# Local attention: from blocks of 64 queries and 96 keys to blocks of 32 and 64, one transpose for two heads, and another order of the steps

## The chip, the cores and the metric

The kernel runs on one core of one Trainium2 chip. The metric is the device time of one execution in microseconds (us); lower is better.

## The reference

The input is a sequence of 2048 rows of 128 numbers. Four sublayers follow each other: softmax attention, a stack of six layers, linear attention, and the same stack again. Each layer of a stack is a local attention of 16 heads of 64 numbers with a window of 32, and a feed-forward part with a gate. The change touches the local attention alone:

```python
bk2, bv2 = (look(bk), look(bv))
mask = (it < jb) | (it > jb + w) | (jb == -1)
sim = jnp.einsum('bhwie,bhwje->bhwij', bq, bk2) * QK_SCALE
sim = jnp.where(mask, -jnp.finfo(sim.dtype).max, sim)
attn = jax.nn.softmax(sim, -1)
out = jnp.einsum('bhwij,bhwje->bhwie', attn, bv2)
```

A query sees the 33 keys from 32 before it to itself. `look` joins a window of 32 keys with the one ahead of it, so 32 queries need 64 keys.

## The kernel before

`local_stack` runs twice, with names that begin with f_ and g_. It loops over six layers. In each layer, the attention goes over 16 tiles of 128 rows: three tiles written out, five rounds of a loop with two tiles each, three written out, and two or three more that only drain what is still under way, beside the first groups of the feed-forward part. There is no scheduler: each engine runs its own program in the order in which it is written, and semaphores tie the programs together. The helper `upto` gives the count to wait for.

A tile has four steps, c = 0 to 3. Step number n = 4t + c starts work n and carries on older work at fixed lags, and `real(t, c, lag)` says if work n - lag exists:

- lag 0: TensorE projects 512 columns of queries or keys (L1172) and, at c = 0 and 2, of values (L1189). ScalarE squares (L985) and copies the values out to `vt` (L995). VectorE sums the squares (L1077), GpSimd takes the inverse root (L929).
- lag 1: VectorE scales (L1071) and rotates (L1098, L1100), GpSimd adds (L934). Lag 2: TensorE turns four pairs of heads (L1246), ScalarE copies them to `qT` (L1014) at even c or `kT` (L1016, L1018) at odd c. At c = 1 the next tile's input is turned (L1161).
- lag 4, for four heads: TensorE puts the mask into PSUM as a product with bf16 constants (L1203), and adds the scores of queries and keys (L1211) to `ps_s`. VectorE takes negated maxima (L1082). ScalarE makes four exponentials (L1003), each with a sum (ACTIVATION_READ_ACCUMULATOR).
- lag 5: VectorE scales the weights to `pn` (L1091). Lag 6: TensorE turns them (L1177), ScalarE copies them from `ps_pT` to `pT` (L989).
- lag 7: TensorE multiplies values with weights into `ps_o` (L1230), ScalarE copies that to `aT` (L1025). At c = 3, TensorE multiplies a whole tile with the output weights (L1240).

Tile rows lie on partitions. A block of 64 queries needs 96 keys, the last 32 of them ahead of the block. So SyncE copies `vt` by DMA into `vw` (L828 to L830), where each block's 96 value rows start at partition 0. ScalarE may overwrite `vt` only when those copies have landed (`ld_vw`). Each of `ps_qk[0]`, `ps_qk[1]`, `ps_v`, `ps_qkT`, `ps_pT` and `ps_o` is a PSUM bank of its own, and `ps_s` is two.

A 4-byte product shows in the trace as two passes, each with its own weight load (LDWEIGHTS). `tile_position` puts a small product on a part of the 128x128 array: scores run on four quarters (64x64), values on two halves (128x64), the others on the whole array.

## Time and profile before

| | |
|---|---|
| runs | 5301.19, 5304.71 (median), 5307.71 us |
| profiled execution | spans 5297.4 us from its first to its last instruction; the profile has no other time of it |
| busy share of the span | TensorE 88%, its weight loads 55%, VectorE 76%, ScalarE 69%, GpSimd 50% |
| TensorE clock granted, mean | 0.957 |
| DMA, mean | 54 GB/s |
| instructions | 148317 |

The busy shares are means over four sublayers with different limits. The first stack runs from about 974 to 3022 us, the second from about 3223 us on. In them TensorE is busy nine tenths of most slices. Busy time of TensorE counts a pass from its first column in to its last out, so passes that overlap make the start-to-start distance the better measure. Times in a timeline are counted from the span's start.

### The profile page before, as it was taken

How to read it: one execution, taken by the hardware profiler on the slowest of the kernel's cores; microseconds unless marked ns; L12 is line 12 of the kernel's file. 1: busy time of each engine (PE TensorE's matmuls, PEld its weight loads, DVE VectorE, ACT ScalarE, POOL GpSimd, SP SyncE). 2: the span in 40 equal slices, each digit the busy share in tenths (PEclk: the TensorE clock that was granted, in tenths of full speed). 3: DMA queues.
4: the chain of work that ended last, by engine and by line, in shares of the span. 5: the costliest groups of instructions: out<-in, count | busy, mean ns of one | idle time of the engine just before them, and what ended most of it. 6: DMA issues, size and time to landing. Idle time of an engine off the chain costs nothing. (4 is left out here: it accounts for less than half of the span.)

```text
span 5297.4 us, 148317 instructions
## 1 busy us (share of the span) xinstructions
PE 4675.9 (88%) x45796; PEld 2897.7 (55%) x45796; DVE 4003.6 (76%) x8097; ACT 3636.0 (69%) x11780; POOL 2657.4 (50%) x2108
## 2 busy tenths in 40 slices
PE   5999999698898998989989767989989989899897
PEld 1333332366565665656656544665656656566565
DVE  7888886587786877868778546878868778687785
ACT  1777777586785876858768514867858778587684
POOL 3000000465665666656656404656656566566564
PEclk6999999899999999999999977999999999999998
DMA  0000000222222222222222302222222222222223
GB/s 13 1 2 1 2 1 1 85 59 72 59 59 77 59 71 60 59 77 59 64 66 60 83 7 85 59 73 59 57 78 59 72 62 57 77 60 69 65 56 93
DMA packets 332305, 288.20 MB, mean 54 GB/s; under 512 B 149102, under 2 KB 290964, under 8 KB 329748
## 3 DMA queue, kind: packets, MB, share of 16 engines
q1 hardware_dynamic: 331028, 281.93, 20.6%
q8 instruction: 254, 4.16, 0.3%
q14 instruction: 255, 2.09, 0.1%
q10 hardware_dynamic: 768, 0.02, 0.0%
HBM read 100.42 MB, written 30.41 MB: 25 GB/s over the span
## 5 line engine op out<-in xcount | busy, mean ns | idle before, releaser
L929 POOL TENSOR_TENSOR g_rn<-g_ss,g_minus_half 128x8 f32<-128x8 f32 x384 | 636.8, 1658 | 299.7 <-DVE g_ss L1077 297.0
L929 POOL TENSOR_TENSOR f_rn<-f_ss,f_minus_half 128x8 f32<-128x8 f32 x384 | 636.8, 1658 | 299.2 <-DVE f_ss L1077 295.9
L425 DVE TENSOR_REDUCE a_maxima<-a_max 128x1 f32<-128x512 f32 x1024 | 651.3, 685 | 148.4 <-PE a_max L539 142.2
L1003 ACT ACTIVATE f_ex<-f_bank,f_nmx 128x96 f32<-128x96 f32 x1536 | 501.5, 338 | 226.8 <-DVE f_nmx L1082 226.8
L1003 ACT ACTIVATE g_ex<-g_bank,g_nmx 128x96 f32<-128x96 f32 x1536 | 501.6, 338 | 226.6 <-DVE g_nmx L1082 226.6
L349 ACT ACTIVATE a_pex<-a_scores 128x512 f32<-128x512 f32 x1024 | 531.7, 607 | 159.6 <-PE a_scores L548 159.6
L934 POOL TENSOR_TENSOR f_qr<-f_t 128x512 f32<-128x512 f32 x384 | 488.4, 1272 | 268.8 <-DVE f_t L1100 268.8
L934 POOL TENSOR_TENSOR g_qr<-g_t 128x512 f32<-128x512 f32 x384 | 488.2, 1271 | 269.0 <-DVE g_t L1100 269.0
L1172 PE MATMUL g_bank<-g_wqkv,g_xT 128*128 128x512 f32 x768 | 407.2, 613 | 30.4 <-ACT g_xT L977 24.3
L1172 PE MATMUL f_bank<-f_wqkv,f_xT 128*128 128x512 f32 x768 | 406.4, 612 | 29.2 <-ACT f_xT L977 24.5
L1077 DVE TENSOR_REDUCE g_ss<-g_sq 128x8 f32<-128x512 f32 x384 | 263.1, 685 | 207.9 <-ACT g_sq L985 207.9
L1077 DVE TENSOR_REDUCE f_ss<-f_sq 128x8 f32<-128x512 f32 x384 | 263.1, 685 | 207.3 <-ACT f_sq L985 207.1
L539 PE MATMUL a_max<-a_stackT 128*128 128x512 bf16 x1024 | 368.3, 397 | 12.4 <-issue 7.2
L280 POOL COPY a_v_head<-a_v_all 128x128 f32 (+1 forms) x16 | 4.6, 290 | 694.5 <-PE a_sums L557 694.5
L548 PE MATMUL a_scores<-a_stackT 128*128 128x512 bf16 x1024 | 318.2, 382 | 24.8 <-ACT a_pex L349 23.9
L1003 ACT ACTIVATION_READ_ACCUMULATOR f_ex<-f_bank,f_nmx 128x1 f32 x1536 | 311.7, 203 | 0.0
L1003 ACT ACTIVATION_READ_ACCUMULATOR g_ex<-g_bank,g_nmx 128x1 f32 x1536 | 311.5, 203 | 0.0
L1246 PE MATMUL f_bank<-f_ident,f_qr 128*128 128x128 f32 x1536 | 247.7, 284 | 47.2 <-POOL f_qr L934 46.4
L1246 PE MATMUL g_bank<-g_ident,g_qr 128*128 128x128 f32 x1536 | 248.5, 285 | 45.2 <-POOL g_qr L934 44.3
L1177 PEld LDWEIGHTS f_bank<-f_ident,f_pn 128*96 128x96 f32 x1536 | 169.5, 126 | 212.8 <-DVE f_pn L1091 129.3
L1177 PEld LDWEIGHTS g_bank<-g_ident,g_pn 128*96 128x96 f32 x1536 | 169.3, 126 | 213.1 <-DVE g_pn L1091 129.2
L1071 DVE SCALAR_TENSOR_TENSOR f_qh<-f_rn,f_bank 128x512 f32<-128x512 f32 x384 | 260.4, 678 | 29.0 <-POOL f_rn L929 29.0
(244 smaller groups left out, 11909.8 us busy)
## 6 DMA issues: line engine op xcount, KB each, us to landing
f_vw<-f_vt SPq DMA_DIRECT2D x96, 384.0 KB, 4.3
g_vw<-g_vt SPq DMA_DIRECT2D x96, 384.0 KB, 4.3
f_vw<-f_vt SPq DMA_DIRECT2D x96, 256.0 KB, 3.5
g_vw<-g_vt SPq DMA_DIRECT2D x96, 256.0 KB, 3.5
f_vw<-f_vt SPq DMA_DIRECT2D x96, 128.0 KB, 2.3
g_vw<-g_vt SPq DMA_DIRECT2D x96, 128.0 KB, 2.3
f_wqkv<-in_f_Wqkv_dram SPq DMA_DIRECT2D x7, 1536.0 KB, 9.5
g_wqkv<-in_f_Wqkv_dram SPq DMA_DIRECT2D x7, 1536.0 KB, 9.3
```

What stands on the lines that cost most here:

```text
L349: act.activation(pex[:, kt % 2, i % NG, :], ps_s[i % 3][:], ACT.Exp).then_inc(act_ex, 1)
L425: dve.tensor_reduce(maxima[:, m // 4, m % 4:m % 4 + 1], ps_max[m % 3][:], AX.X, ALU.max).then_inc(dv_max, 1)
L539: pe.matmul(ps_max[m % 3][:], stackT[:, slot, 0, P * (m // 4):P * (m // 4) + P], stackT[:, slot, 1, GQ * (m % 4):GQ * (m % 4) + GQ], start ...
L548: pe.matmul(ps_s[i % 3][:], stackT[:, slot, 1, P * kt:P * kt + P], stackT[:, slot, 0, GQ * g:GQ * g + GQ], start=True, stop=True).then_inc ...
L929: pool.tensor_tensor(rn[:, b, :], ss[:, b, :], minus_half[:], ALU.pow).then_inc(pl_rn, 1)
L934: pool.tensor_tensor(qr[:, 1 - b, :], t1[:, 1 - b, :], t2[:, 1 - b, :], ALU.add).then_inc(pl_qr, 1)
L1003: last = act.activation(ex[:, b, u, :], ps_s[:, h, KEYS * jj:KEYS * jj + KEYS], ACT.Exp, bias=nmx[:, b, u:u + 1], accum_out=sm[:, b, u:u + 1])
L1071: dve.scalar_tensor_tensor(out=heads(qh[:, 1 - b, :]), in0=rn[:, 1 - b, :].unsqueeze(2).broadcast_to([P, 8, DH]), scalar=1e12, in1=heads(p ...
L1077: dve.tensor_reduce(ss[:, b, :], heads(sq[:, b, :]), AX.X, ALU.add).then_inc(dv_ssq, 1)
L1172: pe.matmul(ps_qk[b][:], xT[:, q, :], wqkv[:, at:at + 512], start=True, stop=True).then_inc(pe_qkv, 1)
L1177: last = pe.transpose(ps_pT[0:KEYS, P * u:P * u + P], pn[:, b, u, :], ident[:])
L1246: last = pe.transpose(ps_qkT[:, P * j:P * j + P], qr[:, b, P * j:P * j + P], ident[:])
```

## The change

- A block is 32 queries and 64 keys (`BLK`, `NB` = 4 blocks in a tile). Scores: 16 products 32x64 on eight parts of the array (64x32) instead of 8 of 64x96 on four. Masks: four 64x128 instead of two 128x192. Row maxima, exponentials and scaled weights have 64 columns per head instead of 96.
- Two heads of 64 weights stand side by side as 128 columns, so one transpose turns both: two transposes in a step instead of four, and the turned weights of the second head lie on partitions 64 to 127. `pT` is half as large and its copy has 256 columns on 128 partitions instead of 512 on 96.
- Values: 16 products with 64 rows, 64 columns of values and 32 of weights, on four quarters, instead of 8 with 128 rows (96 of them keys), 64 and 64, on two halves.
- `vw` holds the second head's values on partitions 64 to 127, so SyncE issues 10 DMAs for a tile (32 or 64 rows of 512 numbers) instead of 3 (32, 64 and 96 rows of 1024), 1 MB instead of 768 KB. ScalarE writes `vt` in another order of columns.
- `ps_pT` and `ps_o` share banks 4 and 5. So the transposes wait for the copy of `aT` of the step before, and the values wait for the copy of `pT` of their own step (`turned`).
- The order in a step changes on TensorE and ScalarE.

```python
turned = min(n - 6, STEPS - 1) if known else n - 6
pe.wait_ge(act_pT, upto(act_pT, L, turned)).then_inc(own["pe"], 1)
```

TensorE in the loop, one step with c = 2, before (ISA is a wait or a count of its own; f_pn are the scaled weights, f_wqkv the projections, f_qr the rotated queries or keys):

```order
L1246 MATMUL f_bank<-f_ident,f_qr 128x128 x4
L1170 ISA
L1172 MATMUL f_bank<-f_wqkv,f_xT 128x512
L1177 MATMUL f_bank<-f_ident,f_pn 96x128 x4
L1183 ISA
L1189 MATMUL f_bank<-f_wqkv,f_xT 128x512
L1203 MATMUL f_bank<-f_mask_bf,f_twice_bf 128x192 x2
L1211 MATMUL f_bank<-f_kT,f_qT 64x96 x8
L1230 MATMUL f_bank<-f_pT,f_vw 64x64 x8
L1246 MATMUL f_bank<-f_ident,f_qr 128x128 x4
```

and in the changed kernel:

```order
L1254 MATMUL f_bank<-f_ident,f_qr 128x128 x4
L1180 MATMUL f_bank<-f_ident,f_pn 128x128 x2
L1186 ISA
L1188 MATMUL f_bank<-f_wqkv,f_xT 128x512
L1193 ISA
L1199 MATMUL f_bank<-f_wqkv,f_xT 128x512
L1216 MATMUL f_bank<-f_pT,f_vw 64x32 x16
L1231 MATMUL f_bank<-f_mask_bf,f_twice_bf 64x128 x4
L1239 MATMUL f_bank<-f_kT,f_qT 32x64 x16
L1254 MATMUL f_bank<-f_ident,f_qr 128x128 x4
```

The transposes of the weights moved to the head of the step, ahead of the projection, and the values (f_pT, f_vw) from behind the scores (f_kT, f_qT) to ahead of the masks.

ScalarE in the same step, before:

```order
L1025 COPY f_aT<-f_bank 128x256
L985 ACTIVATE f_sq<-f_bank 128x512
L987 ISA
L989 COPY f_pT<-f_bank 96x512
L992 ISA
L995 COPY f_vt<-f_bank 128x512
L1003 ACTIVATE f_ex,f_sm<-f_bank,f_nmx 128x96 x4
L1014 COPY f_qT<-f_bank 128x512
L1023 ISA
L1025 COPY f_aT<-f_bank 128x256
```

and in the changed kernel:

```order
L1032 COPY f_kT<-f_bank 128x4x128
L988 ISA
L990 COPY f_pT<-f_bank 128x256
L994 ACTIVATE f_sq<-f_bank 128x512
L997 ISA
L1001 COPY f_vt<-f_bank 128x2x2x128
L1009 ISA
L1011 COPY f_aT<-f_bank 128x256
L1017 ACTIVATE f_ex,f_sm<-f_bank,f_nmx 128x64 x4
L1028 COPY f_qT<-f_bank 128x512
```

The copy of the turned weights (f_pT) moved ahead of the squares (f_sq), and the copy of the outputs (f_aT) from behind the copy of the queries (f_qT) to ahead of the exponentials (f_ex).

The core of the diff:

```diff
-BLK = 64
+BLK = 32
+NB = P // BLK
...
-        ps_pT = banks[4]
-        ps_o = banks[5]
+        ps_pT = ps_po[:, 0, 0:2 * P]
+        ps_o = ps_po[:, :, 2 * P:3 * P]
...
-                    sp.dma_start(vw[0:32, p, 0, :], vt[96:128, 1 - p, :]).then_inc(ld_vw[p], 16)
-                    sp.dma_start(vw[32:96, p, 0, :], vt[0:64, p, :]).then_inc(ld_vw[p], 16)
-                    sp.dma_start(vw[0:96, p, 1, :], vt[32:128, p, :]).then_inc(ld_vw[p], 16)
+                    for jj in range(2):
+                        k, cols = KEYS * jj, slice(512 * jj, 512 * jj + 512)
+                        sp.dma_start(vw[k:k + WINDOW, p, 0, :], vt[P - WINDOW:P, 1 - p, cols]).then_inc(ld_vw[p], 16)
+                        sp.dma_start(vw[k + WINDOW:k + KEYS, p, 0, :], vt[0:BLK, p, cols]).then_inc(ld_vw[p], 16)
+                        for blk in range(1, NB):
+                            r = BLK * blk - WINDOW
+                            sp.dma_start(vw[k:k + KEYS, p, blk, :], vt[r:r + KEYS, p, cols]).then_inc(ld_vw[p], 16)
...
+                    if real(t, c, 6):
+                        act.wait_ge(pe_pT, upto(pe_pT, L, n - 6))
+                        act.wait_ge(pe_o, upto(pe_o, L, n - 8))
+                        act.copy(pT[:, b, :, :], ps_pT.rearrange("p (h q) -> p h q", h=2)).then_inc(act_pT, 1)
                     if real(t, c, 0):
                         act.wait_ge(pe_qkv, upto(pe_qkv, L, n))
                         act.wait_ge(dv_ssq, upto(dv_ssq, L, n - 2))
                         act.activation(sq[:, b, :], ps_qk[b][:], ACT.Square).then_inc(act_sq, 1)
-                    if real(t, c, 6):
-                        act.wait_ge(pe_pT, upto(pe_pT, L, n - 6))
-                        act.wait_ge(pe_o, upto(pe_o, L, n - 8))
-                        act.copy(pT[0:KEYS, b, :, :], ps_pT[0:KEYS, :].rearrange("p (u q) -> p u q", u=4)).then_inc(act_pT, 1)
...
+                        by_pair = vt[:, q, :].rearrange("p (jj g c) -> p g jj c", jj=2, g=4)
+                        act.copy(by_pair[:, 2 * half:2 * half + 2, :, :],
+                                 ps_v[:].rearrange("p (g jj c) -> p g jj c", g=2, jj=2)).then_inc(act_v, 1)
...
+                    if real(t, c, 7):
+
+                        tj, g = t + (c - 7) // 4, (c - 7) % 4
+                        p = (q + (c - 7) // 4) % 2
+                        act.wait_ge(pe_o, upto(pe_o, L, n - 7))
+                        act.wait_ge(pe_Wo, upto(pe_Wo, L, tj - 2))
+                        act.copy(aT[:, p, 2 * g:2 * g + 2, :], ps_o).then_inc(act_aT, 1)
...
-                    if real(t, c, 7):
-
-                        tj, g = t + (c - 7) // 4, (c - 7) % 4
-                        p = (q + (c - 7) // 4) % 2
-                        act.wait_ge(pe_o, upto(pe_o, L, n - 7))
-                        act.wait_ge(pe_Wo, upto(pe_Wo, L, tj - 2))
-                        act.copy(aT[:, p, 2 * g:2 * g + 2, :], ps_o[:, 0:2 * P].rearrange("p (j q) -> p j q", j=2)).then_inc(act_aT, 1)
...
+                    if real(t, c, 6):
+                        if known and n == 6:
+                            pe.wait_ge(dv_fy, upto(dv_fy, L - 1, NF - 1))
+                        pe.wait_ge(dv_pn, upto(dv_pn, L, n - 6))
+                        pe.wait_ge(act_aT, upto(act_aT, L, n - 8))
+                        pe.wait_ge(act_pT, upto(act_pT, L, n - 7))
+                        for h in range(2):
+                            last = pe.transpose(ps_pT[:, P * h:P * h + P],
+                                                pn[:, b, 2 * h:2 * h + 2, :].rearrange("p u c -> p (u c)"), ident[:])
+                        last.then_inc(pe_pT, 1)
                     if real(t, c, 0):
 
                         pe.wait_ge(act_xT, upto(act_xT, L, t))
                         pe.wait_ge(dv_qh, upto(dv_qh, L, n - 2))
                         at = INNER * KIND[c] + 512 * HALF[c]
                         pe.matmul(ps_qk[b][:], xT[:, q, :], wqkv[:, at:at + 512], start=True, stop=True).then_inc(pe_qkv, 1)
-                    if real(t, c, 6):
-                        pe.wait_ge(dv_pn, upto(dv_pn, L, n - 6))
-                        pe.wait_ge(act_pT, upto(act_pT, L, n - 7))
-                        for u in range(4):
-                            last = pe.transpose(ps_pT[0:KEYS, P * u:P * u + P], pn[:, b, u, :], ident[:])
-                        last.then_inc(pe_pT, 1)
...
+                    if real(t, c, 7):
+
+                        tj, g = t + (c - 7) // 4, (c - 7) % 4
+                        p = (q + (c - 7) // 4) % 2
+                        if g == 0:
+                            pe.wait_ge(ld_vw[p], upto(ld_vw[p], L, tj >> 1, 160))
+                        pe.wait_ge(act_aT, upto(act_aT, L, n - 8))
+                        turned = min(n - 6, STEPS - 1) if known else n - 6
+                        pe.wait_ge(act_pT, upto(act_pT, L, turned)).then_inc(own["pe"], 1)
+                        for blk in range(NB):
+                            qs = slice(BLK * blk, BLK * blk + BLK)
+                            for jj in range(2):
+                                k = slice(KEYS * jj, KEYS * jj + KEYS)
+                                for h in range(2):
+                                    r = slice(DH * h, DH * h + DH)
+                                    at = P * g + DH * h
+                                    last = pe.matmul(ps_o[r, jj, qs], vw[k, p, blk, at:at + DH], pT[k, 1 - b, h, qs],
+                                                     start=True, stop=True, tile_position=(KEYS * jj, DH * h))
+                        last.then_inc(pe_o, 1)
...
+                        pe.wait_ge(act_qk, upto(act_qk, L, 4 * t - (3 if g < 2 else 1)))
+                        pe.wait_ge(act_exp, upto(act_exp, L, n - 5)).then_inc(own["pe"], 1)
                         for h in range(2):
-                            if first:
-                                pe.matmul(ps_s[:, h, 0:2 * KEYS], ident_bf[:], mask_bf[:, 0, :], start=True, stop=False)
-                            else:
-                                r = slice(BLK * h, BLK * h + BLK)
-                                pe.matmul(ps_s[:, h, 0:2 * KEYS], twice_bf[r, :], mask_bf[r, 1, :], start=True, stop=False,
-                                          tile_position=(BLK * h, 0))
+                            r = slice(DH * h, DH * h + DH)
+                            for o in (slice(0, DH), slice(DH, P)):
+                                seen = 0 if first and o.start == 0 else 1
+                                pe.matmul(ps_s[o, h, 0:2 * KEYS], twice_bf[r, o], mask_bf[r, seen, :], start=True, stop=False,
+                                          tile_position=(DH * h, o.start))
                         for jj in range(2):
                             j = 2 * g + jj
-                            for blk in range(2):
+                            for blk in range(NB):
                                 o, keys = slice(BLK * blk, BLK * blk + BLK), slice(BLK * blk, BLK * blk + KEYS)
                                 for h in range(2):
                                     r = slice(DH * h, DH * h + DH)
                                     last = pe.matmul(ps_s[o, h, KEYS * jj:KEYS * jj + KEYS], qT[r, j, o], kT[r, j, keys],
                                                      start=False, stop=(jj == 1), tile_position=(DH * h, BLK * blk))
                         last.then_inc(pe_s, 1)
...
-                    if real(t, c, 7):
-
-                        tj, g = t + (c - 7) // 4, (c - 7) % 4
-                        p = (q + (c - 7) // 4) % 2
-                        pe.wait_ge(act_pT, upto(act_pT, L, n - 7))
-                        pe.wait_ge(act_aT, upto(act_aT, L, n - 8))
-                        if known and n == 7:
-                            pe.wait_ge(dv_fy, upto(dv_fy, L - 1, NF - 1))
-                        if g == 0:
-                            pe.wait_ge(ld_vw[p], upto(ld_vw[p], L, tj >> 1, 48))
-                        for jj in range(2):
-                            j = 2 * g + jj
-                            for blk in range(2):
-                                for h in range(2):
-                                    r = slice(DH * h, DH * h + DH)
-                                    at = P * jj + BLK * blk
-                                    last = pe.matmul(ps_o[r, at:at + BLK], vw[:, p, blk, P * j + DH * h:P * j + DH * h + DH],
-                                                     pT[:, 1 - b, 2 * h + jj, BLK * blk:BLK * blk + BLK], start=True, stop=True,
-                                                     tile_position=(0, DH * h))
-                        last.then_inc(pe_o, 1)
```

## Rows read from the trace of the kernel before

**Rows 1.** Windows: two tiles; length, then busy (instructions) of each engine.

```profile
1104.44:1139.00 34.56, 33.31 (x396) 22.35 (x395) 29.33 (x59) 28.71 (x107) 23.34 (x17) 1.00 0.23 57
```

**Rows 2.** TensorE's timeline, one tile: start, length, line, shapes, passes [idle before].

```profile
1102.01 0.26 PE L1203 MATMUL f_bank<-f_mask_bf,f_twice_bf 64*128 64x192 bf16 x2 [0.20 <-ACT f_ex L1003]
...
1103.55 2.05 PE L1240 MATMUL f_bank<-f_wo,f_aT 128*128 128x128 f32 x16
1105.44 0.60 PE L1246 MATMUL f_bank<-f_ident,f_qr 128*128 128x128 f32 x4
1105.88 1.02 PE L1172 MATMUL f_bank<-f_wqkv,f_xT 128*128 128x512 f32 x2
1106.74 0.60 PE L1177 MATMUL f_bank<-f_ident,f_pn 128*96 128x128 f32 x4
1107.17 1.02 PE L1189 MATMUL f_bank<-f_wqkv,f_xT 128*128 128x512 f32 x2
1108.13 0.26 PE L1203 MATMUL f_bank<-f_mask_bf,f_twice_bf 64*128 64x192 bf16 x2
1108.32 0.56 PE L1211 MATMUL f_bank<-f_kT,f_qT 64*64 64x96 f32 x16
1108.81 0.69 PE L1230 MATMUL f_bank<-f_pT,f_vw 128*64 128x64 f32 x16
1109.42 0.66 PE L1246 MATMUL f_bank<-f_ident,f_qr 128*128 128x128 f32 x4
...
1120.84 2.05 PE L1240 MATMUL f_bank<-f_wo,f_aT 128*128 128x128 f32 x16
```

**Rows 3.** The same timeline cut at 1102.21: the score passes begun by then.

```profile
1102.19 0.31 PE L1211 MATMUL f_bank<-f_kT,f_qT 64*64 64x96 f32 x3
```

**Rows 4.** Timeline of TensorE in the linear attention: 33 columns move past 128.

```profile
3086.07 2.65 PE L1603 MATMUL b_bank<-b_v_one,b_kp 128*128 128x33 f32 x23
```

**Rows 5.** Timeline of ScalarE around the copies of queries, keys and outputs.

```profile
1100.46 0.34 ACT L1003 ACTIVATE f_ex<-f_bank,f_nmx 128x96 f32<-128x96 f32 x1 [0.27 <-DVE f_nmx L1082]
...
1101.65 0.21 ACT L1003 ACTIVATION_READ_ACCUMULATOR f_ex<-f_bank,f_nmx 128x1 f32 x1
...
1101.74 0.59 ACT L1014 COPY f_qT<-f_bank 128x512 f32<-128x512 f32 x1
...
1102.20 0.40 ACT L1025 COPY f_aT<-f_bank 128x256 f32<-128x256 f32 x1
...
1106.08 0.30 ACT L1016 COPY f_kT<-f_kT 128x128 f32<-128x128 f32 x1 [0.35 <-PE f_bank L1246]
...
1106.89 0.38 ACT L1025 COPY f_aT<-f_bank 128x256 f32<-128x256 f32 x1
```

**Rows 6.** Timeline of VectorE: row maxima and scaled weights.

```profile
1099.88 0.55 DVE L1082 TENSOR_REDUCE f_nmx<-f_bank 128x4 f32<-128x384 f32 x1
...
1100.55 0.56 DVE L1091 TENSOR_TENSOR f_pn<-f_ex,f_rd 128x384 f32<-128x384 f32 x1
...
1109.09 0.56 DVE L1082 TENSOR_REDUCE f_nmx<-f_bank 128x4 f32<-128x384 f32 x1 [0.59 <-PE f_bank L1211]
```

**Rows 7.** Timeline of the weight loads: the transposes' first.

```profile
1101.16 0.39 PEld L1177 LDWEIGHTS f_bank<-f_ident,f_pn 128*96 128x96 f32 x4 [0.65 <-DVE f_pn L1091]
```

**Rows 8.** Timeline of ScalarE's value copy and the DMA issues behind it.

```profile
1099.58 0.61 ACT L995 COPY f_vt<-f_bank 128x512 f32<-128x512 f32 x1
...
1100.41 0.53 SPq L828 DMA_DIRECT2D f_vw<-f_vt  x1
...
1101.63 0.60 SPq L830 DMA_DIRECT2D f_vw<-f_vt  x1
...
1103.38 0.75 SPq L794 DMA_DIRECT2D f_xs<-xf  x1
```

**Rows 9.** The page, part 6: KB of an issue, median us to landing.

```profile
f_vw<-f_vt SPq DMA_DIRECT2D x96, 128.0 KB, 2.3
```

**Rows 10.** DMA queues from 1080 to 1200 us: all that moved data or instructions.

```profile
q1 hardware_dynamic: 5712, 6.88, 23.2%
```

28 lines of the change are left out of this document (12 added, 16 removed).

## The prediction

> **What bounds the kernel now.** First the windows. Two tiles inside the loop over tiles take 34.56 us, and TensorE is busy in 33.31 of them, VectorE in 29.33, ScalarE in 28.71, GpSimd in 23.34, at the full clock (1.00, the 2.4 GHz level) [rows 1]. So TensorE bounds a tile, and three others stand close behind. Next the timeline of TensorE over one tile, read from start to start, because the lengths overlap [rows 2]: output projection 1.89 (1103.55 to 1105.44), turning of queries or keys 0.44, projection of queries or keys 0.86, four transposes of the weights 0.43, projection of values 0.96, masks 0.19, scores 0.49, values 0.61. The same projection of a 512-column half takes 0.86 where another of its kind follows, and 0.96 where the masks follow: 0.10 goes into the change from the whole array to a split one, and I charge this 0.10 at each such change. From one output projection to the next a tile takes 17.29 us [rows 2]. Added over its four steps (c = 0 to 3), with two value projections, one output projection and a transposed input (0.11, a quarter of the four transposes), the work comes to about 16.2 us. About 1 us is waiting, such as the 0.20 ahead of the masks at 1102.01, for ScalarE's exponentials [rows 2].
>
> **TensorE's work after.** Per step: two transposes instead of four, 0.43 to 0.22. Masks: the part that streams was 0.19 - 0.10 = 0.09 for 192 columns, so 0.06 for 128, and they need no change of mode behind the values, which use the same quarters; one 0.10 of four is saved. Scores: a projection pass moves 512 columns in 0.43 (0.86 for two), 0.84 ns a column. The 8 products ran as 4 rounds on 4 quarters; now 16 run on 8 eighths, again 4 rounds, each 32 columns shorter: 0.49 - 0.10 - 4 x 0.027 = 0.28. This needs eight pieces of the array to work at once. That pieces overlap is seen: by 1102.21, 0.02 after the first, three score passes of 0.3 us each are under way [rows 3]. Values: 8 rounds of 64 columns on 2 halves become 8 rounds of 32 columns on 4 quarters. But the moving side isn't what sets a round: where only 33 columns move past 128 columns of weights, 23 passes take 2.65 us [rows 4], 0.11 each, what 128 columns need at 0.84 ns. A round is thus bound by the larger side, here 64 columns of weights, and I take the value group as before, 0.61 - 0.10 = 0.51, although it moves half the data. Sum per step: 0.21 + 0.03 + 0.11 + 0.10 = 0.45 less, 1.8 us less per tile: TensorE's own work falls to some 14.4 us.
>
> **Why this doesn't arrive: a loop of waits.** The turned weights and the outputs now share a bank, so the values of a step wait for ScalarE's copy of the weights turned in this same step, and the scores stand behind the values. ScalarE makes that copy after the previous step's exponentials and its copy of queries or keys. So each step waits for: scores, maxima, exponentials, query or key copy, weights copy, values, scores. Before, the values waited only for a copy one step old, and the scores not for the values at all. The terms: maxima start to exponentials start 0.58 (1099.88 to 1100.46), less 128 of 384 columns at VectorE's rate (0.13, estimated from 0.56 us for 384 columns and a fixed part): 0.45. Four exponentials 1.28 (1100.46 to 1101.74), each 32 columns shorter (about 0.027): 1.17. Query copy 0.46 (1101.74 to 1102.20); key copy in two pieces 0.81 (1106.08 to 1106.89). Weights copy, 128x256 as the output copy now: 0.39 (0.40 and 0.38). From ScalarE's last write to TensorE's first pass 0.15 (exponentials end 1101.86, masks start 1102.01) [rows 2, 5, 6]. Values to scores start: 0.51 + 0.06 + 0.10 = 0.67. Scores, start to last end: 0.56 - 0.11 = 0.45. Then 0.04 to the reader (TensorE ends 1106.04, ScalarE starts 1106.08) [rows 2, 5].
>
> Step by step, maxima to maxima:
>
> - c = 0 to 1 (query copy): 0.45 + 1.17 + 0.46 + 0.39 + 0.15 + 0.67 + 0.45 + 0.04 = 3.78.
> - c = 1 to 2 (key copy): ScalarE would let the values start at 0.45 + 1.17 + 0.81 + 0.54 = 2.97. But the transposes, moved to the step's head, now wait unhidden for the scaled weights: these start 0.67 after the maxima and take 0.56 (1099.88, 1100.55), shortened twice by 0.13 they end at 0.97, and the weight load follows 0.05 later, as 1101.16 follows 1101.11 [rows 6, 7]. Then 0.22 + 0.86 + 0.86 + 0.10: values at 3.06. With 1.16 behind: 4.22.
> - c = 2 to 3: 3.78 again.
> - c = 3 to 0: TensorE is bound by itself: 0.28 + 0.10 + 1.89 + 0.44 + 0.22 + 0.86 + 0.96 + 0.67 = 5.42.
> - At c = 0 a reader that first computes what it waits for starts late: the maxima at 1109.09 stand 0.21 behind the scores' end at 1108.88 instead of 0.04 [rows 2, 6]; 0.17 once.
>
> Sum 17.37. The layout holds no small waits beside its loop, and before had about 1 us of them on top of TensorE's work; most here are in the loop already, so I add 0.13 and take 17.5, against 17.29.
>
> The rest hides. VectorE saves 0.26 a step and GpSimd nothing; neither is the last to be waited for, VectorE with 29.33 / 8 - 0.26 = 3.4 us of work in the shortest step of 3.8. ScalarE's value copy writes other strides, same size: nothing, in the idle time before the outputs' copy. If that gap were gone it would cost its 0.6 us twice a tile.
>
> **DMA.** SyncE issues 10 copies of vt into vw per tile instead of 3, and 1 MB instead of 768 KB. Issues start 0.61 apart (1100.41 to 1101.63 is two), the first 0.22 behind the value copy's end at 1100.19 [rows 8]. The last goes out 5.7 after that end, and 128 KB landed 2.3 after its issue [rows 9]: 8.0 us. ScalarE may not overwrite vt before. From the end of a tile's second value copy to the next tile's first there are about 3.78 + 5.42 - 0.6 = 8.6 us. It fits by 0.6. Behind it on SyncE stand the input loads of a tile two ahead and the residual's store and load, which have a tile's time.
>
> **Sum.** +0.21 us per tile. Per layer I count 15 tiles at that pace (13 or so steady, run-in and run-out worth two), 12 layers: +38. In the run-out, where nothing fills TensorE, the loop without query copy is 3.3 against 2.8 before (0.58 + 1.28 + 0.15 + 0.19 + 0.56 + 0.04): two steps a layer, +12. Together +50. The profiled execution spans 5297.4 and would span 5347; the runs stand 7 above that span (5304.7 median). I forecast 5355, about 1% slower.
>
> **Rivals.**
>
> 1. Forecast, the loop of waits: 5290 to 5420, chance 0.45 (a tenth of the total, within it, would read as no change).
> 2. Faster: a round of values costs only its 32 moving columns, weights loading hidden in four quarters. The group falls from 0.51 to 0.29, which every step sees: 0.88 off, a tile of 16.6, 5190. For it: nothing in the trace loads 64-column weights behind 32 moving ones. Against: [rows 4]. It decides for faster where values to masks fall under 0.45. Chance 0.22.
> 3. Four quarters load weights more slowly than two halves: a value round as long as a score round now, 96 x 0.84 ns = 0.08 instead of 0.51 / 8 = 0.06: 0.02 x 8 x 4 = 0.64 more, a tile of 18.15, 5475. For it: twice the loads in the same time as in the value group now. Against: the scores already load four quarters per round. Chance 0.18.
> 4. The DMAs are late: issues of 0.75, as one of 128 rows at 1103.38 [rows 8], with their gaps 0.79 apart, land at 9.6 instead of 8.0, and every tile waits 1.0: 5535. Chance 0.08.
> 5. The loop doesn't hold (ScalarE always ahead): TensorE bound at 14.4, 4785. ScalarE's share speaks against it. Chance 0.02.
> 6. Issue, not streaming, sets the pace: 16 score passes in 0.39 are one in 0.024. 64 passes in scores and values then take 1.56 instead of 0.79, 3.1 more per tile, 5910. Against: three begun within 0.02 [rows 3]. Chance 0.03. Such a floor is what the Trainium skill gives for 1 to 64 columns (TensorE: Matmul & The Clock Gate, Back-to-back issue gap: about 60 cycles, 25 ns); across pieces of the array this trace doesn't keep to it.
> 7. Code loading: the loop body holds 396 products and 395 weight loads now [rows 1] and gets 256 more of each; if it no longer stays on the engine, each of its 60 returns costs at least the 2.3 in which a small DMA lands [rows 9]: 140 more, 5495. Now nothing but data is moved between 1080 and 1200 us [rows 10], so 800 instructions stay. Chance 0.02. The skill says both (Runtime: NRT & Kernel Launch, Instruction fetch mechanics): 2048 instructions for TensorE, by which 1300 fit, and only two blocks of 256, which this trace contradicts.
>
> **How the numbers follow.** Likeliest 5355. The range takes in most of 2 and 3: 5220 to 5490. 0.2% (about 11 us) is what a measurement of this kernel can tell. Faster 0.28 (cases 2, 5 and a little of 1), same 0.12, slower 0.60.
>
> **What would show it.** Tile of 17.5; about 3.8 us from maxima to maxima at c = 0 to 1 and 2 to 3; TensorE waiting ahead of the values for ScalarE's weights copy there, and ahead of the transposes for VectorE; TensorE's share well under 90% in the loop; value group to masks 0.5; weights copy 0.39; no wait of ScalarE's value copy for DMA. Wrong if the value group is far from 0.5, or if the value copy waits for its DMA.

## The result, and the profile after

| | before | after |
|---|---|---|
| median | 5305.73 us | 5497.13 us |
| range, 4 runs each | 5301.19 to 5307.71 | 5494.66 to 5501.46 |
| profiled execution | 5297.4 | 5492.9 |

The changed kernel is slower: ratio 1.0361, 95% interval 1.0346 to 1.0376, or 191 us. The forecast was 5355 (50 us more) and its range ended at 5490. The sign came true, and so did the loop of waits, but the loop gives only 71 of the 191 us. One of the four runs of own_banks_drained, further below, took 5788 us at a lower granted clock, and its numbers leave it out.

From the page of the changed kernel: busy times, and the granted clock in 40 slices.

```profile
PE 4492.7 (82%) x70372; PEld 2726.4 (50%) x70372; DVE 3840.0 (70%) x8097; ACT 3476.6 (63%) x11778; POOL 2657.6 (48%) x2108
...
PEclk6999999899998999999999878999989999999998
```

Windows of it; columns as in [rows 1]. The first is two steady tiles, the others lead from the output projection of tile 13 (counted from 0) to that of tile 14, and from there to the first feed-forward product of the layer.

```profile
1113.31:1148.71 35.40, 30.64 (x667) 19.91 (x650) 27.80 (x59) 27.09 (x107) 23.37 (x16) 1.00 0.27 70
1272.25:1289.44 17.19, 10.50 (x320) 8.19 (x309) 6.97 (x19) 10.12 (x46) 4.18 (x3) 0.91 0.52 156
1289.44:1303.82 14.38, 11.16 (x144) 10.16 (x137) 7.83 (x22) 3.61 (x14) 10.37 (x11) 0.64 0.16 40
```

Two tiles take 35.40 us, and TensorE is busy in 30.64 of them, where it was in 33.31 of 34.56 [rows 1]. It has less to do, and waits more. In the last window the mean granted clock is 0.64, part of it at the 1.2 GHz level; before, the whole stretch from 1258.31 to 1283.05 was at 1.00.

TensorE's timeline of one tile, to set beside [rows 2]:

```profile
1113.36 2.05 PE L1248 MATMUL f_bank<-f_wo,f_aT 128*128 128x128 f32 x16
...
1117.71 0.67 PE L1216 MATMUL f_bank<-f_pT,f_vw 64*64 64x32 f32 x32
1118.27 0.25 PE L1231 MATMUL f_bank<-f_mask_bf,f_twice_bf 64*64 64x128 bf16 x4
...
1120.19 0.44 PE L1180 MATMUL f_bank<-f_ident,f_pn 128*128 128x128 f32 x2 [0.70 <-DVE f_pn L1097]
...
1121.81 0.67 PE L1216 MATMUL f_bank<-f_pT,f_vw 64*64 64x32 f32 x32 [0.22 <-ACT f_pT L990]
1122.27 0.27 PE L1231 MATMUL f_bank<-f_mask_bf,f_twice_bf 64*64 64x128 bf16 x4
1122.47 0.46 PE L1239 MATMUL f_bank<-f_kT,f_qT 64*32 64x64 f32 x32
...
1124.08 0.44 PE L1180 MATMUL f_bank<-f_ident,f_pn 128*128 128x128 f32 x2 [0.57 <-DVE f_pn L1097]
...
1130.05 0.67 PE L1216 MATMUL f_bank<-f_pT,f_vw 64*64 64x32 f32 x32 [0.33 <-ACT f_pT L990]
```

The values start at 1117.71 and the masks at 1118.27 at c = 0, 1121.81 and 1122.27 at c = 1: a value group takes 0.46 to 0.56, and 0.51 was forecast. New are the waits: transposes for VectorE's scaled weights (0.70, 0.57), values for ScalarE's copy of the turned weights (0.22, 0.33). Over the first stack they are grouped in the view of waits (waited for, total us, times, longest):

```profile
PE f_bank L1180 <- DVE f_pn L1097: 165.2, 266, 1.5
...
PE f_bank L1216 <- ACT f_pT L990: 81.2, 201, 1.5
...
ACT f_vt L1001 <- DMA f_vw<-f_vt: 46.6, 39, 2.1
```

The third row is a wait that the forecast had ruled out. ScalarE and VectorE around c = 1 to 2:

```profile
1123.51 0.31 ACT L1017 ACTIVATE f_ex<-f_bank,f_nmx 128x64 f32<-128x64 f32 x1 [0.60 <-DVE f_nmx L1088]
...
1124.69 0.31 ACT L1030 COPY f_kT<-f_kT 128x128 f32<-128x128 f32 x1
1125.03 0.59 ACT L1032 COPY f_kT<-f_bank 128x512 f32<-128x512 f32 x1
1125.51 0.38 ACT L990 COPY f_pT<-f_bank 128x256 f32<-128x256 f32 x1
```

```profile
1123.06 0.42 DVE L1088 TENSOR_REDUCE f_nmx<-f_bank 128x4 f32<-128x256 f32 x1 [0.17 <-PE f_bank L1239]
...
1127.40 0.42 DVE L1088 TENSOR_REDUCE f_nmx<-f_bank 128x4 f32<-128x256 f32 x1 [0.30 <-PE f_bank L1239]
```

The loop can be read off: maxima at 1123.06, exponentials at 1123.51, key copies at 1124.69 and 1125.03, weights copy at 1125.51, the next maxima at 1127.40. In this step the transposes at 1124.08, which had waited for the scaled weights, end the loop with the projections behind them, as forecast; the values start at 1126.16, 0.27 behind the weights copy.

To say where the 191 us lie, I took the starts of all output projections in both stacks and averaged over the 12 layers (tiles counted from 0):

| us per layer | before | after | own_count_ahead | dma_and_fill | own_banks_drained |
|---|---|---|---|---|---|
| tile 0 to 13, 13 intervals | 223.9 | 230.3 | 229.8 | 229.6 | 230.4 |
| to tile 14 | 14.35 | 18.38 | 18.39 | 17.08 | 16.59 |
| to tile 15 | 8.28 | 10.86 | 11.09 | 11.36 | 9.12 |
| feed-forward, and run-in of the next layer | 92.8 | 95.9 | 93.9 | 92.3 | 96.2 |
| sum | 339.3 | 355.5 | 353.1 | 350.3 | 352.4 |

The sum is 16.2 a layer, 194 for 12 layers. Of it, 6.4 lie in the first row, 6.6 in the two drained intervals, and 3.1 in the last row. The last row has three parts. From the last output projection to the first feed-forward product it takes 3.9 us instead of 2.1, from there to the next layer's first projection 44.2 instead of 46.4, and from there to its first output projection, the run-in, 47.9 instead of 44.3. The three kernels at the right are among the experiments.

TensorE in the drained tiles of the changed kernel, in the first layer (17.19 and 10.86 us; the interval to tile 14 is 17.19 to 19.20 in the twelve layers, where the kernel before has 14.4 in each):

```profile
1276.11 0.67 PE L1216 MATMUL f_bank<-f_pT,f_vw 64*64 64x32 f32 x32 [1.15 <-ACT f_pT L990]
...
1280.00 0.67 PE L1216 MATMUL f_bank<-f_pT,f_vw 64*64 64x32 f32 x32 [1.19 <-ACT f_pT L990]
...
1284.21 0.67 PE L1216 MATMUL f_bank<-f_pT,f_vw 64*64 64x32 f32 x32 [1.52 <-ACT f_pT L990]
...
1287.72 1.08 PE L1216 MATMUL f_bank<-f_pT,f_vw 64*64 64x32 f32 x32 [0.55 <-ACT f_pT L990]
...
1289.44 3.76 PE L1248 MATMUL f_bank<-f_wo,f_aT 128*128 128x128 f32 x16
...
1294.90 0.67 PE L1216 MATMUL f_bank<-f_pT,f_vw 64*64 64x32 f32 x32 [0.87 <-ACT f_pT L990]
1296.10 0.41 PE L1180 MATMUL f_bank<-f_ident,f_pn 128*128 128x128 f32 x2 [0.53 <-issue]
1297.06 1.08 PE L1216 MATMUL f_bank<-f_pT,f_vw 64*64 64x32 f32 x32 [0.55 <-ACT f_pT L990]
1298.67 1.08 PE L1216 MATMUL f_bank<-f_pT,f_vw 64*64 64x32 f32 x32 [0.53 <-issue]
1300.30 3.46 PE L1248 MATMUL f_bank<-f_wo,f_aT 128*128 128x128 f32 x16 [0.56 <-ACT f_aT L1011]
```

Value group to value group takes 3.89, 4.21 and 3.51 here. The value groups at 1287.72, 1297.06 and 1298.67 are 1.08 long instead of 0.67, and the output projections 3.76 and 3.46 instead of 2.05: the lower clock, with a return to full speed between, at 1294.90. It fell in the stretch in which TensorE stood still for 1.15 to 1.52 us ahead of three value groups, and then 1.15 us ahead of the transposes at 1286.48, which already take 0.69 instead of 0.44.

### The profile page after: what moved, and what is told of

Read it like the earlier page. It is cut to its first block and busy times, and to the rows that moved or that the text cites. A ratio compares the mean times of both kernels' runs of the same rounds, so it can differ in the third digit from the quotient of the medians.

```text
span 5492.9 us, 199267 instructions
## 1 busy us (share of the span) xinstructions
PE 4492.7 (82%) x70372; PEld 2726.4 (50%) x70372; DVE 3840.0 (70%) x8097; ACT 3476.6 (63%) x11778; POOL 2657.6 (48%) x2108
## 5 line engine op out<-in xcount | busy, mean ns | idle before, releaser
L1017 ACT ACTIVATE g_ex<-g_bank,g_nmx 128x64 f32<-128x64 f32 x1536 | 462.1, 313 | 227.5 <-DVE g_nmx L1088 227.3
L1017 ACT ACTIVATE f_ex<-f_bank,f_nmx 128x64 f32<-128x64 f32 x1536 | 462.2, 314 | 217.8 <-DVE f_nmx L1088 217.3
L1083 DVE TENSOR_REDUCE f_ss<-f_sq 128x8 f32<-128x512 f32 x384 | 263.2, 686 | 254.5 <-ACT f_sq L994 240.0
L1083 DVE TENSOR_REDUCE g_ss<-g_sq 128x8 f32<-128x512 f32 x384 | 263.2, 685 | 253.9 <-ACT g_sq L994 239.8
L1216 PEld LDWEIGHTS f_bank<-f_pT,f_vw 64*64 64x64 f32 x12288 | 230.3, 140 | 348.1 <-issue 348.1
L1216 PEld LDWEIGHTS g_bank<-g_pT,g_vw 64*64 64x64 f32 x12288 | 229.7, 139 | 344.6 <-issue 344.6
L1216 PE MATMUL f_bank<-f_pT,f_vw 64*64 64x32 f32 x12288 | 267.1, 226 | 91.3 <-ACT f_pT L990 88.2
L1216 PE MATMUL g_bank<-g_pT,g_vw 64*64 64x32 f32 x12288 | 266.6, 226 | 88.3 <-ACT g_pT L990 85.1
L1180 PE MATMUL g_bank<-g_ident,g_pn 128*128 128x128 f32 x768 | 166.2, 299 | 184.4 <-DVE g_pn L1097 169.2
L1180 PE MATMUL f_bank<-f_ident,f_pn 128*128 128x128 f32 x768 | 166.2, 299 | 183.8 <-DVE f_pn L1097 170.4
```

What stands on the lines that cost most here:

```text
L1017: last = act.activation(ex[:, b, u, :], ps_s[:, h, KEYS * jj:KEYS * jj + KEYS], ACT.Exp, bias=nmx[:, b, u:u + 1], accum_out=sm[:, b, u:u + 1])
L1083: dve.tensor_reduce(ss[:, b, :], heads(sq[:, b, :]), AX.X, ALU.add).then_inc(dv_ssq, 1)
L1180: last = pe.transpose(ps_pT[:, P * h:P * h + P], pn[:, b, 2 * h:2 * h + 2, :].rearrange("p u c -> p (u c)"), ident[:])
L1216: last = pe.matmul(ps_o[r, jj, qs], vw[k, p, blk, at:at + DH], pT[k, 1 - b, h, qs], start=True, stop=True, tile_position=(KEYS * jj, DH * h))
```

## The experiments

Each kernel ran beside the kernel before on the same chip; ratios are to that kernel. They are variants of the changed kernel unless said otherwise.

### Is it the loop of waits? q_last and q_last_turn_later

```diff
 # ScalarE, step n
                         act.copy(pT[:, b, :, :], ...).then_inc(act_pT, 1)
+                    if real(t, c, 3):      # query or key copy of the step before
+                        ...
-                    if real(t, c, 2):      # behind the exponentials
-                        ...
 # q_last_turn_later, TensorE: transposes of pn (lag 6) behind the projection of queries or keys
```

> Changed kernel, but ScalarE copies queries or keys only after the weights copy (pT) of the next step. Theory A, the loop of waits (scores, maxima, exponentials, query or key copy, weights copy, values, scores): the query copy's 0.46 us leaves the loop in two of the four steps, c = 0 to 1 and 2 to 3 (3.89 becomes 3.4); c = 1 to 2 stays at 4.3, since the transposes wait there for the scaled weights; c = 3 to 0 stays at 5.6, bound by TensorE. A tile of 16.8 instead of 17.70, 13 such tiles in 12 layers -140, the run-out about -15: about 5340. Theory B, the value passes themselves or the DMAs hold the tile: no change, 5490 to 5500.

> As q_last, and TensorE's transposes of the weights stand behind the projection again. Theory A: the wait of the transposes for the scaled weights is hidden by the 0.86 us projection, so c = 1 to 2 falls from 4.3 to about 3.7 (bound now by exponentials, weights copy, key copy, scores), the others as in q_last: a tile of 16.2, about 5245, faster than both kernels. Theory B (the transposes' place doesn't matter): as q_last.

Measured: q_last 5420.7 us, ratio 1.0229 (1.0207 to 1.0251), steady tile 17.05. q_last_turn_later 5379.0, ratio 1.0139 (1.0122 to 1.0156), steady tile 17.01. An order of instructions on ScalarE alone brings 77 us, so theory B falls; but less came than theory A gave (5340 and 5245). One reason is a second loop that the move made longer. ScalarE, and then VectorE, of q_last_turn_later:

```profile
1119.19 0.38 ACT L990 COPY f_pT<-f_bank 128x256 f32<-128x256 f32 x1
1119.45 0.62 ACT L999 COPY f_qT<-f_bank 128x512 f32<-128x512 f32 x1
1119.92 0.64 ACT L1007 ACTIVATE f_sq<-f_bank 128x512 f32<-128x512 f32 x1
...
1121.65 0.31 ACT L1030 ACTIVATE f_ex<-f_bank,f_nmx 128x64 f32<-128x64 f32 x1 [0.66 <-DVE f_nmx L1088]
```

```profile
1120.59 0.69 DVE L1083 TENSOR_REDUCE f_ss<-f_sq 128x8 f32<-128x512 f32 x1 [0.26 <-ACT f_sq L1007]
1121.20 0.41 DVE L1088 TENSOR_REDUCE f_nmx<-f_bank 128x4 f32<-128x256 f32 x1
```

TensorE's scores had ended at 1120.83 (1120.38 and 0.45), yet the maxima start at 1121.20. In VectorE's program the sums of squares (L1083) stand ahead of them; they wait for ScalarE's squares (L1007), which I had put behind the query copy. Exponentials, weights copy, query copy, squares, sums, maxima: that loop closes without TensorE. Another cost lies outside the steady tiles: ScalarE's value copy waited for `vw` for 122 us in q_last (both stacks) against 91 in the changed kernel. They lie in the run-in, in the first three tiles of the loop and behind it, none in the steady tiles. So they don't explain the 17.05, and in q_last_turn_later they are fewer (78 us).

### Order or shared banks? old_order

```diff
 # TensorE: projection, transposes, value projection, scores, values (as before the change)
 # ScalarE: squares, weights copy, values copy, exponentials, query or key copy, output copy
```

> Changed kernel (small blocks, shared banks, values on four quarters) with the order of before on both engines: TensorE projection, transposes, value projection, scores, values; ScalarE squares, weights copy, values copy, exponentials, query or key copy, output copy. Theory A, the shared banks make the loop whatever the order: the transposes wait for the output copy of the step before, which stands behind exponentials and query or key copy; 3.5, 4.8, 3.5 and 5.5 us a step, a tile of 17.3 to 17.8, 5440 to 5510. Rival: the move of values and transposes ahead is what costs, so a tile of about 16.4 or less and 5295 or less.

Measured: 5704.8 us, ratio 1.0760 (1.0742 to 1.0778), a steady tile of 19.15. The old order with the new banks is the slowest of all, so the new order is not what costs. TensorE's transposes of two steps, then ScalarE ahead of the second:

```profile
1122.04 0.41 PE L1186 MATMUL f_bank<-f_ident,f_pn 128*128 128x128 f32 x2 [0.83 <-issue]
...
1126.32 0.41 PE L1186 MATMUL f_bank<-f_ident,f_pn 128*128 128x128 f32 x2 [1.01 <-issue]
```

```profile
1125.85 0.38 ACT L1032 COPY f_aT<-f_bank 128x256 f32<-128x256 f32 x1
```

The output copy ends at 1126.23, and the transposes start 0.09 later, after TensorE had waited 1.01 us. The page puts that wait down to "issue"; the program has the transposes wait for the output copy, because both touch bank 4. Theory A named this wait, but gave 17.3 to 17.8: at c = 3 to 0, exponentials start to exponentials start took 6.51 instead of 5.5. There the key copy must wait for the output projection and the turning of the keys, and the whole chain follows it. No run gives the steady tiles separate banks, so that the banks cause these waits is read from the program and the trace.

### The DMA part: own_count_ahead

```diff
-                    for jj in range(2):
-                        sp.dma_start(vw[k:k + WINDOW, p, 0, :], vt[P - WINDOW:P, 1 - p, cols]).then_inc(ld_vw[p], 16)
+                    for jj in range(2):   # both first, with a semaphore of their own
+                        sp.dma_start(vw[k:k + WINDOW, p, 0, :], vt[P - WINDOW:P, 1 - p, cols]).then_inc(ld_vh[p], 16)
+                    for jj in range(2):
                         ...
-                        act.wait_ge(ld_vw[1 - q], upto(ld_vw[1 - q], L, (t - 1) >> 1, 160))
+                        act.wait_ge(ld_vh[1 - q], upto(ld_vh[1 - q], L, (t - 1) >> 1, 32))
+                        act.wait_ge(ld_vw[q], upto(ld_vw[q], L, (t - 2) >> 1, 128))
```

> Changed kernel, with only the DMA part altered: the two copies into vw that read the last 32 rows of the tile before (the other half of vt) are issued first and have a semaphore of their own, and ScalarE's value copy waits for them and for the whole set of one tile earlier instead of for all ten. Theory D, one slow DMA issue (1.47 us instead of 0.57 at 1056.45) eats the 0.6 us of slack and delays the value copy by up to 1.66 us: the tiles of 18.0 to 18.6 among those of 17.70 disappear, 0.65 us a layer and some more in the last tiles, 5480 to 5490. Rival, those tiles have another cause or the wait was hidden: no change, 5497.

Measured: 5466.3 us, ratio 1.0297 (1.0280 to 1.0314): 31 us less, twice what was expected, and no wait for `vw` ahead of a value copy is left in the view of waits. In the changed kernel one issue of SyncE's queue, and then ScalarE:

```profile
1055.84 0.56 SPq L831 DMA_DIRECT2D f_vw<-f_vt  x1
1056.45 1.47 SPq L832 DMA_DIRECT2D f_vw<-f_vt  x1
```

```profile
1065.72 0.59 ACT L1001 COPY f_vt<-f_bank 128x512 f32<-128x512 f32 x1 [1.66 <-DMA f_vw<-f_vt]
```

The second issue takes 1.47 instead of 0.56, so the last of the ten starts 6.6 us behind the first instead of 5.7. ScalarE stands idle for 1.66, and its value copy starts 5.87 behind the output projection, where in the steady tile it is 4.64 (1113.36 to 1118.00). The forecast's 0.6 us of slack and the 0.9 of the issue make only 0.3 of these 1.2; the rest, a later landing, I did not separate. Intervals of 18.0 to 18.6 instead of 17.70 follow, at least one in each layer of the first stack. Most of the 31 us lie in the run-in, which falls from 47.9 to 45.5 us a layer.

Such issues are not rare, and they have their place. In the changed kernel 82 of the 1920 issues of `vw` take over 1 us, and every one of the 82 overlaps a packet of 16 KB on the DMA queue that reads instructions, q8. Of the 1728 issues that overlap none, the longest takes 0.86. Before the change 2 of 576 took over 1 us, both beside such a packet. From the two pages, before and after:

```profile
q8 instruction: 254, 4.16, 0.3%
```

```profile
q8 instruction: 350, 5.73, 0.4%
```

The 96 packets more are 8 a layer. TensorE's program got some 256 instructions longer in each of eight tiles, six written out and two in the loop. In the first layer q8 moves nothing from 1080 to 1226 us, while the loop repeats, and in that stretch no issue of `vw` takes over 1 us and, from 1084 us on, no value copy waits for `vw`. In both stacks the 78 waits lie in the run-in, in the first three tiles of the loop and in the tiles behind the loop. own_count_ahead still has 86 issues over 1 us, and no value copy waits for them. The reading of code thus goes together with the late copies; that it causes them is not shown, since no run changes the code alone.

### The clock in the drained tiles: fill_runout, fill_runout_more, dma_and_fill

```diff
+            def filler(L, cols):          # result not used
+                pe.wait_ge(dv_qh, upto(dv_qh, L, STEPS - 2))
+                pe.matmul(ps_qk[0][:, 0:cols], ident[:], wo[:, 0:cols // P, :]..., start=True, stop=True)
+                        if known and t >= NT:     # ahead of the values
+                            filler(L, 512 if t == NT else 256)
 # fill_runout_more: also ahead of the first transposes of f_xn, and of transposes and output projection at t = 17
 # dma_and_fill: fill_runout_more and own_count_ahead
```

> Changed kernel with idle work for TensorE in the drained tiles (t = 16, 17): one product of 512 (t = 16) or 256 columns (t = 17) ahead of each value group, where TensorE waits for ScalarE anyway; its result is not used. Theory C, a lower granted clock in the run-out costs time there: the granted clock stays at 1.00 from 1285 to 1304 us, the value group takes 0.67 there instead of 1.08 and the output projection 2.05 instead of 3.46 to 3.76; about 4.5 us a layer, in all about 5445. Rival: TensorE only waits longer for the others, so less than 10 us change; or the extra products fill no gap and cost up to 6 us a layer, 5570.

> As fill_runout, with idle products also where TensorE waits for the first normalised feed-forward rows (two of 512 columns), ahead of the transposes and of the output projection at t = 17 (256 columns each). Theory C: the granted clock stays at 1.00 until 1303 us, the output projections of t = 16 and 17 take 2.05 each, the last intervals are 16.5 and about 9.3 us instead of 17.2 to 18.5 and 10.9: 3.2 us a layer less, about 5460. Rival: the clock falls all the same, or the added products take what it gives back: 5485 to 5500.

> Changed kernel with own_count_ahead and fill_runout_more together: no change to the loop of waits. If the late DMAs (31 us) and the lower clock (34 us) are separate costs, they add up: about 5432, and the 127 us that are left over the kernel before are the loop, steady 0.42 us in some 13 tiles of 12 layers (66) and the rest in the drained tiles. If they cover the same time: 5455 to 5465.

Measured: fill_runout 5490.8 us, ratio 1.0345 (1.0328 to 1.0363), within the noise of the changed kernel. The clock stood at 0.99 until 1292, and fell to 0.50 right behind, in a gap that was left unfilled. The interval to tile 14 is 16.88 on average where it was 18.38, and the one to tile 15 is 12.18 where it was 10.86: what the clock gave back in the first was lost in the second. fill_runout_more: 5462.5, ratio 1.0289 (1.0272 to 1.0306), 35 us less. Its two last output projections:

```profile
1290.33 2.05 PE L1258 MATMUL f_bank<-f_wo,f_aT 128*128 128x128 f32 x16
...
1301.47 2.05 PE L1258 MATMUL f_bank<-f_wo,f_aT 128*128 128x128 f32 x16
```

Both take 2.05 again, and the stretch between them has a granted clock of 1.00. But it isn't shorter (11.14): the filler stands ahead of some transposes. Averaged over the layers, the interval to tile 14 gains 1.1 us (17.30), the one to tile 15 loses 0.3 (11.12), and 1.8 are gained behind the last output projection, which takes 2.05 instead of 3.46 or more: 2.1 us instead of 3.9 to the first feed-forward product. dma_and_fill: 5438.5, ratio 1.0245 (1.0227 to 1.0263). The two parts gave 31 and 35 and together 59, so they are nearly separate costs; 131 us remain.

### The shared banks in the drained tiles: own_banks_drained

```diff
+        def out_banks(t, n):
+            return ps_qk2[:, :, 2 * P:3 * P] if isinstance(t, int) and n > 4 * NT else ps_o
-                        turned = min(n - 6, STEPS - 1) if known else n - 6
+                        turned = n - 6
+                        if known and n > 4 * NT:
+                            turned = n - 7
 # and transposes no longer wait for the output copy from step 66 on;
 # three waits are added that guard the two banks
```

> Changed kernel; only from the second step of tile 16 on, the value products go to two banks that the finished projections have left free, instead of the banks that they share with the turned weights. So in the drained tiles the values no longer wait for ScalarE's copy of the weights turned in the same step, nor the transposes for the output copy; the steady tiles stay at 17.70. Theory A: the shared banks make the run-out longer, about 5 us a layer (interval to the output projection of tile 14: 17.2 to 18.5 becomes 14.5 to 15.5; to that of tile 15: 10.9 becomes 8.5 to 9.5), so about 5440. Rival: the run-out's length comes from the lower clock and from the rows of the feed-forward part; less than 12 us change, 5485 to 5500.

Measured: 5462.8 us, ratio 1.0283 (1.0261 to 1.0304). Value groups and the last output projection:

```profile
1280.16 0.67 PE L1226 MATMUL f_bank<-f_pT,f_vw 64*64 64x32 f32 x32
...
1283.81 1.08 PE L1226 MATMUL f_bank<-f_pT,f_vw 64*64 64x32 f32 x32
...
1287.35 1.08 PE L1226 MATMUL f_bank<-f_pT,f_vw 64*64 64x32 f32 x32
...
1294.22 0.67 PE L1226 MATMUL f_bank<-f_pT,f_vw 64*64 64x32 f32 x32 [0.57 <-issue]
...
1295.42 0.67 PE L1226 MATMUL f_bank<-f_pT,f_vw 64*64 64x32 f32 x32 [0.16 <-issue]
1296.62 0.67 PE L1226 MATMUL f_bank<-f_pT,f_vw 64*64 64x32 f32 x32 [0.53 <-issue]
1297.84 2.05 PE L1258 MATMUL f_bank<-f_wo,f_aT 128*128 128x128 f32 x16 [0.56 <-ACT f_aT L1015]
```

Value group to value group is 3.65 and 3.54 at t = 16, where it was 4.21 and 3.51, and 1.20 twice at t = 17, where it was 2.16 and 1.61. The two drained intervals give 3.5 us a layer back (29.24 to 25.71 in the table), 42 in all, where 5 a layer were expected; the kernel gains 34 us by the medians and 41 by the ratios. The clock still fell (value groups of 1.08 at 1283.81), but at other times: at t = 17 the value groups take 0.67 here, and two of the three took 1.08. The wait for `vw` is still there. So about half of what the drained tiles lost goes with the banks, a part of it perhaps by way of the clock.

### Can the changed blocks win? loops_cut, wo_in_halves and what follows

```diff
 # loops_cut = own_count_ahead, and
 # TensorE: transposes behind the projection (and behind the input's, c = 1)
 # ScalarE even c: weights copy, key copy, squares, values copy, output copy, exponentials
 # ScalarE odd c: weights copy, squares, input copy, query copy, last keys' copy, output copy, exponentials
 # wo_in_halves = loops_cut, and ahead of the values:
+                    if c % 2 and real(t - 2, 0, 0):
+                        for j in range(2 * c - 2, 2 * c + 2):
+                            last = pe.matmul(ps_y[:, P * (c // 2):P * (c // 2) + P], aT[:, q, j, :], wo[:, j, :],
+                                             start=(j % 4 == 0), stop=(j % 4 == 3))
```

The sums `ps_y` of wo_in_halves lie in free columns of bank 5. wo_in_halves_fill adds fillers; wo_fill_early_stats also loads the first feed-forward rows ahead of the next layer's weights, and takes their statistics at c = 2 of tile 16.

> As own_count_ahead, with three moves. ScalarE: key copy behind the weights copy at even steps; at odd steps the query copy and the small copy of the last keys after the squares, ahead of the output copy. TensorE: the transposes of the weights behind the projection. Theory A extended by what q_last_turn_later showed (exponentials, weights copy, query or key copy, squares, VectorE's sums of squares, maxima is a second loop of 3.7 to 4.1 us a step): both loops shrink to 3.4 to 3.7, TensorE bounds the step with the output projection at 5.5: a tile of 16.1 to 16.4 instead of 17.70, about 5250, faster than before. If the loops aren't what bounds it: 5380, as q_last_turn_later.

> As loops_cut, and the output projection is cut into two sums of four products, at c = 1 and c = 3 ahead of the values, so that TensorE's work is even over the four steps (about 3.6 us each); VectorE adds two sums instead of one (0.3 us a tile more). Theory A: every step takes 3.6 to 3.9, a tile of 14.9 to 15.5, about 5100. Rival, TensorE's sum of work is what bounds loops_cut: no change to it.

> As wo_in_halves, with idle products of 128 to 512 columns where TensorE waits in the drained tiles. Its clock fell to the lower level from about 1241 to 1271 us (1.08 for a value group, 1.92 for half an output projection), 30 us of a layer: with the clock up, about 4 us a layer less, 5080. Rival: the waits there are VectorE's and ScalarE's and the time stays: 5120 to 5130.

> As wo_in_halves_fill, and the feed-forward's first rows are loaded before the next layer's weights and their statistics taken at c = 2 of tile 16 instead of behind it: the wait of 4.39 us for the first normalised rows at 1258.08 falls to under 1 us: a further 3 us a layer, 5045. Rival: the scaled weights' path through the last steps covers it, no change to wo_in_halves_fill.

| | median us | ratio (95%) | steady tile |
|---|---|---|---|
| loops_cut | 5209.3 | 0.9817 (0.9800 to 0.9833) | 16.41 |
| wo_in_halves | 5130.9 | 0.9666 (0.9650 to 0.9682) | 15.50 |
| wo_in_halves_fill | 5126.9 | 0.9647 (0.9625 to 0.9669) | 15.50 |
| wo_fill_early_stats | 5121.7 | 0.9641 (0.9622 to 0.9661) | 15.50 |

Half an output projection and the value groups around it in wo_in_halves:

```profile
1118.51 1.06 PE L1217 MATMUL f_bank<-f_wo,f_aT 128*128 128x128 f32 x8
1119.50 0.67 PE L1240 MATMUL f_bank<-f_pT,f_vw 64*64 64x32 f32 x32
...
1123.06 0.67 PE L1240 MATMUL f_bank<-f_pT,f_vw 64*64 64x32 f32 x32
...
1126.88 0.67 PE L1240 MATMUL f_bank<-f_pT,f_vw 64*64 64x32 f32 x32
```

Values to values is 3.56 and 3.82 where an uncut output projection made one step 5.6. Both tiles lie at the upper end of what was expected (16.1 to 16.4, 14.9 to 15.5), and loops_cut and wo_in_halves beat the kernel before by 1.8 and 3.3%. loops_cut came 41 us below its 5250, wo_in_halves 31 us above its 5100. The last two kernels were to shorten the drained tiles, and gain 4 and 9 us with overlapping intervals, as their rivals said. They don't settle why. In wo_in_halves_fill the granted clock is up until 1255 us and then falls all the same (0.73 from 1255 to 1265, 0.50 to 1275); in wo_fill_early_stats the wait for the first normalised rows is still 1.59 us, not under 1. What bounds the drained tiles of wo_in_halves stays open. The kernel before was not run with these orders, so how much of the 3.3% the smaller blocks bring, and how much the order alone, is not shown either.

## Why the prediction was too low, point by point

**TensorE's work falls to 14.4 us a tile: right in kind.** Its busy time fell by 1.3 us a tile where 1.8 were forecast for its work, and with other orders a tile of 15.50 was reached. The value group as long as before (0.51 forecast, 0.46 to 0.56) was right; rival 2, which needed it under 0.45, and rival 3 fall.

**The loop of waits: right, sized too small.** Step by step, forecast and measured from exponentials to exponentials (the steady tile from 1110.13): 3.78 and 3.88 (c = 0 to 1), 4.22 and 4.35, 3.78 and 3.89, 5.59 (with the 0.17) and 5.61. Most of the 0.1 in each of three steps is VectorE's start behind the scores: 1122.47 and 0.46 end at 1122.93 and the maxima start at 1123.06, 0.13 later, where the sum had 0.04 from a single ScalarE row. The forecast's allowance of 0.13 a tile did not cover it: 17.70 instead of 17.5. Over 13 intervals it is 5.9 us a layer without the DMA's part (229.8 against 223.9), 71 us, where +0.21 in 15 tiles gave 38.

**"In the run-out ... two steps a layer, +12": the step that failed most.** The two drained intervals grew by 6.6 us a layer, 79 us. The sum took the loop at 3.3 "without query copy" for two steps. But tile 16 still has four score steps, and query and key copies of tile 15 in three of them, so its value groups stand 3.89 and 4.21 apart, and in tile 17, where no scores are left, transposes, weights copy, values and output copy now follow one another through the shared banks: the last two value groups stand 2.16 and 1.61 behind the one ahead. With own_banks_drained 42 of the 79 us go. The lower clock is in it too: with fillers that kept the clock up, fill_runout has 16.88 us to tile 14 where the changed kernel has 18.38, 1.5 us a layer or 18 us. The two parts can cover the same time, and the longer ScalarE work ahead of the copies was not separated from them.

**The clock: not in the sum at all.** The forecast took durations at full clock everywhere. Filling the gaps gave 35 us back, more than half of it behind the last output projection. Where TensorE's products are on a serial chain, nothing hides a slower pass.

**"It fits by 0.6 us": wrong, 31 us.** The slack held in the steady tiles, where no value copy waits. It was no margin in the tiles around them, where issues take up to 1.9 us. A value copy that waits for its DMA was named as a sign of being wrong, and it came. Rival 4 had the mechanism, with every tile late; late were the run-in, the first tiles of the loop and the last ones of a layer.

**Rivals 5 to 7.** TensorE was not the bound (5). 16 score products with 32 passes start at 1122.47 and are followed by the next group at 1122.86 in the trace, 0.39 us, 0.012 each, so no issue floor of 0.024 shows (6). The steady loop ran with all its instructions and no wait for code seen between tiles, every tile within 0.05 us of 17.70 where no DMA was late (7). Outside the steady tiles q8 does read code, with 8 packets a layer more than before; the forecast looked for code loading in the loop's returns alone.

Together: 71 (loop, steady) + 79 (drained tiles) + 37 (feed-forward and run-in, which dma_and_fill brings back to 92.3, below before) + 7 (late DMAs in the first row of the table) = 194, against 191 measured.

## What to carry to other kernels

When a change puts two buffers into one bank, follow the waits that this adds around the whole loop, and list the work of every engine that lies on it; then look for the next loop behind it before moving anything. Size the run-in and the run-out by themselves, step by step and with the clock that gaps in TensorE's work lead to: over the twelve layers the two drained intervals cost 79 us, the thirteen others 71. A change of blocks and the order that suits it belong together: the same small blocks cost 3.6% in the given order, and gained 3.3% with the copies in another one, the output projection cut in two, and a count of its own for two DMAs. And a margin that is read in the steady tiles holds for them alone: look at the tiles around them too.
